# Window sums from four products of 128 columns, a scale at the front of the slot, and later product and side slots

**Profile.** One profiled execution on the slowest core, in us unless ns is written; L12 is line 12 of the kernel. 1 busy time (PEld: TensorE's weight loads), 2 busy tenths in 40 slices (PEclk: granted clock), 3 DMA queues, 4 the chain that ended last, 5 costly groups with the idle time before them and its releaser, 6 DMA issues.

```text
span 2160.3 us, 34936 instructions
## 1 busy us (share of the span) xinstructions
PE 2012.6 (93%) x11812; PEld 1281.8 (59%) x11903; DVE 1795.9 (83%) x3204; ACT 1600.7 (74%) x3122; POOL 682.2 (32%) x1704
## 2 busy tenths in 40 slices
PE   3889999999999999999999999999999999999876
PEld 1555566655666666665666666665566666666542
DVE  4888888897888888888888898888788888888834
ACT  3788877778777777788677888777787777788720
POOL 0122233332233333332233333333333333333332
PEclk9999999999999999999999999999999999999997
DMA  2698888776788878786678777787667877777810
GB/s 68 130 173 164 159 153 153 148 134 121 141 153 151 148 146 152 147 154 135 121 140 153 151 154 151 152 151 132 119 131 147 149 149 140 144 147 146 155 32 15
DMA packets 1083173, 297.47 MB, mean 138 GB/s; under 512 B 1068156, under 2 KB 1070684, under 8 KB 1082996
## 3 DMA queue, kind: packets, MB, share of 16 engines
q1 hardware_dynamic: 1080224, 293.94, 72.5%
q10 hardware_dynamic: 2772, 1.31, 0.2%
HBM read 18.35 MB, written 8.39 MB: 12 GB/s over the span
## 4 chain that ended last, share of the span: by engine, by line
PE 61%; DVE 18%; ACT 7%; DMA 6%; issue 6%; POOL 1%; SPq 0%; DVEq 0%; POOLq 0%; ACTq 0%
PE psS L958 18%; PE ps L1060 10%; DVE probs L706 7%; PE psO L976 7%; PE psO L978 7%; PE psO L977 7%; DMA turned_p<-split 6%; DVE split L716 5%; PE ps L1014 3%; ACT probs L461 2%; PE ps L1004 2%; PE ps L1056 2%; ACT split L472 2%; PE ps L997 1%; PE ps L1032 1%
## 5 line engine op out<-in xcount | busy, mean ns | idle before, releaser
L461 ACT ACTIVATE probs<-psS,nb,sc 128x1024 f32<-128x1024 f32 x512 | 614.8, 1201 | 235.8 <-DVE probs L706 234.2
L706 DVE TENSOR_SCALAR_CACHE_REDUCE probs<-psS,nsc 128x1024 bf16<-128x1024 f32 x512 | 655.0, 1279 | 146.2 <-PE psS L958 142.8
L716 DVE SCALAR_TENSOR_TENSOR split<-probs,weight,split 128x1024 f16<-128x1024 f32 x512 | 660.0, 1289 | 27.8 <-ACT split L472 21.7
L976 PE MATMUL psO<-turned_p,vh 128*128 128x256 f16 x2048 | 558.7, 273 | 34.3 <-DMA turned_p<-split 32.3
L472 ACT ACTIVATE split<-probs,weight 128x1024 f16<-128x1024 f32 x512 | 585.4, 1143 | 5.4 <-DMA turned_p<-split 2.0
L978 PE MATMUL psO<-turned_p,vl 128*128 128x256 f16 x2048 | 558.8, 273 | 0.0
L977 PE MATMUL psO<-turned_p,vh 128*128 128x256 f16 x2048 | 558.7, 273 | 0.0
L958 PE MATMUL psS<-kh,qh 128*128 128x512 f16 x1024 | 304.9, 379 | 10.4 <-ACT probs L461 7.9
L958 PE MATMUL psS<-kh,ql 128*128 128x512 f16 x1024 | 304.6, 379 | 0.0
L958 PE MATMUL psS<-kl,qh 128*128 128x512 f16 x1024 | 304.6, 379 | 0.0
L976 PEld LDWEIGHTS psO<-turned_p,vh 128*128 128x128 f16 x2048 | 200.8, 98 | 127.0 <-ACT zg L479 36.0
(11 more groups left out here) (175 smaller groups left out, 2433.2 us busy)
## 6 DMA issues: line engine op xcount, KB each, us to landing
h<-x_in SPq DMA_DIRECT2D x32, 256.0 KB, 3.9
turned_p<-split SPq DMA_TRANSPOSE x512, 4.3
tt<-x_in SPq DMA_DIRECT2D x32, 256.0 KB, 3.8
out<-ob SPq DMA_DIRECT2D x32, 256.0 KB, 3.3
ew_s<-expert_w ACTq DMA_DIRECT2D x1, 512.0 KB
wkv_s<-l_wkvT ACTq DMA_DIRECT2D x1, 128.0 KB
bkv_s<-l_bkv_rows ACTq DMA_DIRECT2D x1, 128.0 KB
turned_p<-c_sel ACTq DMA_DIRECT2D x1, 96.0 KB
```

The lines of the kernel that those rows point to most:

```text
L461: nc.scalar.activation(probs[:, k % RP, :], bank("scores", k), ACT.Exp, scale=sc[:, :], bias=nb[:, t % 2, g:g + 1], accum_out=rowsum[:, t ...
L706: v.tensor_scalar(probs[:, k % RP, 0:KG // 2].bitcast(bf16), bank("scores", k), nsc[:, :], None, ALU.mult, ALU.min, accum_out=nb[:, t % 2, ...
L716: v.scalar_tensor_tensor(split[:, k % RH, 1, :], probs[:, k % RP, :], weight[:, t % 2, g:g + 1], split[:, k % RH, 0, :], ALU.mult, ALU.sub ...
L976: mm(dst, vh[:, kt, :], high, start=(kt == 0), stop=False)
```

**Old kernel.**

| what | value |
|---|---|
| time, median of 3 runs | 2164.01 us |
| profiled execution, its own time | 2162.18 us |
| its span | 2160.3 us |
| TensorE matmul busy | 2012.6 us (93%) |
| VectorE busy | 1795.9 us (83%) |
| ScalarE busy | 1600.7 us (74%) |
| GpSimd busy | 682.2 us (32%) |
| granted TensorE clock, mean | 0.991 |

**Reference program.**

```python
# B = 4, S = 4096, D = 128, bs = 256, halo = 255, W = bs + 2 * halo
k_pad = jnp.pad(k, ((0, 0), (halo, halo), (0, 0)));  v_pad = ...
k_win = k_pad[:, idx, :]; v_win = v_pad[:, idx, :]   # the block with 255 tokens on either side
attn = jnp.einsum('bnqh,bnkh->bnqk', q_blk, k_win) * scale
out = jnp.einsum('bnqk,bnkh->bnqh', attn, v_win)
```

**Change tried.**

- The two token masks are joined: `v3` holds for each tile of 128 tokens v itself and a masked v in which only the block's first token (even tiles) or last token (odd tiles) is kept. GpSimd makes it in one operation instead of two, after two small operations at the start that build the mask.
- TensorE makes four products of 128 columns for a block: the first key's, the two that sum over all tokens, and the last key's.
- VectorE adds the sum over all tokens into two windows and copies it into the third, and then subtracts the last key's product from the window behind and the first key's from the window ahead. Between the two it waits for its own `window_step`.
- The scale of the window (`scale_window`) stands at the front of ScalarE's slot 12 instead of at its back.
- The products with the values, the values' projection and the side work begin one slot later; the queries' projection too (`QUERY_LEAD` 7 to 6). `turn_gates` and `store_gates` go from slot 14 to 15.
- On VectorE `split_low` goes ahead of `invert_total`; on GpSimd `join_sums` goes ahead of `side`.

```diff
-    PV_START = 11
-    SIDE_START = 27
+    PV_START = 12
+    SIDE_START = 28
-    KEY_LEAD, QUERY_LEAD = 2, 7
-    VALUE_SLOT, STAT_SLOT, GROUP_SLOT, NORM_SLOT = 5, 1, 3, 5
+    KEY_LEAD, QUERY_LEAD = 2, 6
+    VALUE_SLOT, STAT_SLOT, GROUP_SLOT, NORM_SLOT = 6, 1, 3, 5
...
             def mask_edges(m):
                 pool.wait_ge(l1_kv_stored, 2 * m + 2)
-                for s in (0, 1):
-                    last = nc.gpsimd.tensor_tensor(v3[:, :, 2 * s, :], v3[:, :, 1, :],
-                                                   edges[:, s, :].unsqueeze(2).to_broadcast([P, 4, P]), ALU.mult)
-                last.then_inc(edges_masked, 1)
+                nc.gpsimd.tensor_tensor(v3[:, :, 1, :], v3[:, :, 0, :],
+                                        edges[:, 0, :].unsqueeze(2).to_broadcast([P, 4, P]), ALU.mult).then_inc(edges_masked, 1)
...  GpSimd, loop over slots
+                if slot in TOTAL_AT:
+                    join_sums(TOTAL_AT[slot])
                 if slot in SIDE_AT:
                     side(*SIDE_AT[slot])
-                if slot in TOTAL_AT:
-                    join_sums(TOTAL_AT[slot])
...  ScalarE
-                if has(n, 2):
-                    if j == 12:
-                        scale_window(n - 2, min(n, NALL))
-                    if j == 14:
+                    if j == 15:
                         store_gates(n - 3)
             for slot in range(END):
+                if slot in SIDE_AT and SIDE_AT[slot][1] == 12 and has(SIDE_AT[slot][0], 2):
+                    scale_window(SIDE_AT[slot][0] - 2, min(SIDE_AT[slot][0], NALL))
                 if slot - DELAY in SCORE_AT:
                     split_high(*SCORE_AT[slot - DELAY])
...  VectorE, add_windows (ps0 holds: all tokens, first key, last key)
-                first = ring_slot(m, i)
-                if first + 1 < WR:
-                    have = mst[:, first:first + 2, :].rearrange("p a n -> p (a n)")
-                    v.tensor_tensor(have, ps0[:, 0:2 * P], have, ALU.add)
-                ...
-                v.tensor_copy(mst[:, ring_slot(m, i + 2), :], ps0[:, 2 * P:3 * P]).then_inc(window_added, 1)
+                if m % NCH == 0 and i == 0:
+                    v.tensor_copy(own, every)
+                elif ring_slot(m, i) + 1 < WR:
+                    have = mst[:, ring_slot(m, i):ring_slot(m, i) + 2, :]
+                    v.tensor_tensor(have, every.unsqueeze(1).to_broadcast([P, 2, P]), have, ALU.add)
+                else: ...
+                v.tensor_copy(ahead, every).then_inc(window_step, 1)
+                dve.wait_ge(window_step, 2 * m + i + 1)
+                if m % NCH or i:
+                    v.tensor_tensor(behind, behind, last_key, ALU.subtract)
+                v.tensor_tensor(ahead, ahead, first_key, ALU.subtract).then_inc(window_added, 1)
...  VectorE, loop over slots
+                if slot - DELAY in SCORE_AT:
+                    split_low(*SCORE_AT[slot - DELAY])
                 if slot - 1 in TOTAL_AT:
                     invert_total(TOTAL_AT[slot - 1])
-                if slot - DELAY in SCORE_AT:
-                    split_low(*SCORE_AT[slot - DELAY])
...  TensorE, l1_block
-                for u in range(2):
-                    last = mm(ps0[:, 0:3 * P], k3[:, 2 * i + u, :],
-                              v3[:, 2 * i + u, :, :].rearrange("p a n -> p (a n)"), start=(u == 0), stop=(u == 1))
+                first, second = 2 * i, 2 * i + 1
+                mm(ps0[:, P:2 * P], k3[:, first, :], v3[:, first, 1, :], start=True, stop=True)
+                mm(ps0[:, 0:P], k3[:, first, :], v3[:, first, 0, :], start=True, stop=False)
+                mm(ps0[:, 0:P], k3[:, second, :], v3[:, second, 0, :], start=False, stop=True)
+                last = mm(ps0[:, 2 * P:3 * P], k3[:, second, :], v3[:, second, 1, :], start=True, stop=True)
```

More of the change, by code:

```diff
@@ L121, in conv_attn_hybrid_kernel @@
         k3 = sb("k3", [P, 4, P])
-        v3 = sb("v3", [P, 4, 3, P])
+        v3 = sb("v3", [P, 4, 2, P])
         mst = sb("mst", [P, WR, P])
@@ L163, in conv_attn_hybrid_kernel @@
         offset_made, scaled, norm_turned, normed = (sem(n) for n in ("offset_made", "scaled", "norm_turned", "normed"))
+        edge_step, window_step = sem("edge_step"), sem("window_step")
         centred, centred_stored = sem("centred"), sem("centred_stored")
@@ L402, in _ @@
             pool.wait_ge(consts_loaded, CONSTS)
+            nc.gpsimd.tensor_tensor(edges[:, 0, :], edges[:, 0, :], edges[:, 1, :], ALU.mult).then_inc(edge_step, 1)
+            pool.wait_ge(edge_step, 1)
+            nc.gpsimd.tensor_scalar(edges[:, 0, :], edges[:, 0, :], -1.0, 1.0, ALU.mult, ALU.add).then_inc(edge_step, 1)
+            pool.wait_ge(edge_step, 2)
             pool.wait_ge(consts_made, 6)
@@ L737, in l1_keys_values @@
                                 bkv1_s[:, 0:P].unsqueeze(1).to_broadcast([P, 2, P]), ALU.add)
-                v.tensor_tensor(v3[:, 2 * i:2 * i + 2, 1, :], kv[:, :, P:2 * P],
+                v.tensor_tensor(v3[:, 2 * i:2 * i + 2, 0, :], kv[:, :, P:2 * P],
                                 bkv1_s[:, P:2 * P].unsqueeze(1).to_broadcast([P, 2, P]), ALU.add).then_inc(l1_kv_stored, 1)
@@ L746, in add_windows @@
                     dve.wait_ge(window_added, 2 * m + i)
+                every, first_key, last_key = (ps0[:, part * P:(part + 1) * P] for part in range(3))
+                behind, own, ahead = (mst[:, ring_slot(m, i + part), :] for part in range(3))
                 if m % NCH == 0 and i == 0:
[L748 to L751, removed]
-                first = ring_slot(m, i)
-                if first + 1 < WR:
-                    have = mst[:, first:first + 2, :].rearrange("p a n -> p (a n)")
-                    v.tensor_tensor(have, ps0[:, 0:2 * P], have, ALU.add)
-                else:
-                    for part in (0, 1):
-                        have = mst[:, ring_slot(m, i + part), :]
-                        v.tensor_tensor(have, ps0[:, part * P:(part + 1) * P], have, ALU.add)
-                v.tensor_copy(mst[:, ring_slot(m, i + 2), :], ps0[:, 2 * P:3 * P]).then_inc(window_added, 1)
+                    v.tensor_copy(own, every)
+                elif ring_slot(m, i) + 1 < WR:
+                    have = mst[:, ring_slot(m, i):ring_slot(m, i) + 2, :]
+                    v.tensor_tensor(have, every.unsqueeze(1).to_broadcast([P, 2, P]), have, ALU.add)
+                else:
+                    v.tensor_tensor(behind, every, behind, ALU.add)
+                    v.tensor_tensor(own, every, own, ALU.add)
+                v.tensor_copy(ahead, every).then_inc(window_step, 1)
[3 more added lines that the diff above has]
+                v.tensor_tensor(ahead, ahead, first_key, ALU.subtract).then_inc(window_added, 1)
             def l1_residual(m):
```

**Estimate beforehand.** The prediction took TensorE to bound the kernel where the change acts. It summed 2164 - 17 (block sums) - 5 (waits) + 4 (image changes) + 3 (fill and drain) = 2149 us, range 2136 to 2164.

**After the run.** The kernel now needs 0.59% more time.

The changed kernel takes 2176.08 us (median of 4 runs, 2174.41 to 2178.20) against 2163.89 us for the kernel before: ratio 1.0059, 95% interval 1.0047 to 1.0070. It is slower, by about 12 us.

The account below looks back on a forecast made before the run.

Parts of the forecast that it names:

- TensorE bounds the kernel, so a term of its own work is worth nearly its full length: From 1600 to 2000 us TensorE's matmuls are busy 391.67 of 400 us, so its savings should count nearly in full.
- The products a slot later absorb VectorE's 1.2 us a chunk, so it leaves the path: In slots 10 and 11, products about 4 us later outweigh VectorE's about 1.2 us delay, giving back perhaps 5 us.
- The saving on TensorE's side of the sum: Block sums as four 128-column products: 1.03 us instead of 1.29, saving 17 us over 64 blocks, or 27 us.
- The moved slots: Work one slot later: perhaps 5 us given back in steady stretches, about 3 us added to filling and draining.
- The 4 us that VectorE's added work was to cost at the changes of image: At the three changes of image, where VectorE and ScalarE set the pace, the change costs about 4 us.
- The moved scale and GpSimd's order: GpSimd and the moved scale were said only to relieve waits of a microsecond, with no term in the sum.
- The rival: VectorE's later minimum holds up the score banks every chunk; its 36 us land on the path: 2186 us; slower 0.09.

**Why the prediction was wrong.**

The kernel was forecast at 2149 us and took 2176.08.

**The main cause.** The change adds two subtractions of 128 columns to VectorE in each of 64 blocks. With the wait in front of them they hold VectorE for 0.51 us a block, 33 us in all, in slots where VectorE runs nearly without a gap. With them left out the changed kernel took 2153.5 us, 22.6 us less, at the same mean granted clock (0.987). Put into the kernel before on its own, the new block sums made it 22.7 us slower (2185.9 against 2163.2 us), in spite of TensorE's saving. The loss is seen on TensorE as a wait for ScalarE's copy of the value products, 53.8 us in the changed kernel: the copy stands behind an exponential in ScalarE's queue, and this queue has waited for VectorE's minimum of the scores. With the copy ahead of that exponential the changed kernel, subtractions and all, took 2154.7 us, and the wait was 14.4 us. So the loss needed both, VectorE's added work and the place of the copy.

**"TensorE bounds the kernel, so a term of its own work is worth nearly its full length": this step failed.** It rested on 391.67 busy us of 400 in a steady stretch. That share is an average over slots of two kinds. In slots with expert products VectorE has room (15.6 of 18 us busy from 1214 to 1232 us). In the six short slots at the end of a chunk, where the block products lie, it has next to none (17.4 of 18 us busy from 1192 to 1210 us, and 16.5 of 17 us in the kernel before). TensorE shows as busy all 18 us there, and loses afterwards what it gained, at the next hand-over. The short products save 0.40 us a block, 26 us in all; two kernels that differ by these products, their mask and the form of VectorE's additions, with the same number of VectorE instructions and no subtractions, took 2157.4 and 2153.5 us. So 26 us of TensorE's work were worth 3.9 us. The Trainium skill ("Perfetto Trace Analysis", Optimization Strategy) says that a kernel may have several regimes with a different most-contended engine in each. This case agrees by what the runs cost and gained, with regimes that alternate within each chunk of about 60 us; by busy time alone TensorE leads in both stretches (18.0 and 17.9 of 18 us).

**"The products a slot later absorb VectorE's 1.2 us a chunk, so it leaves the path": this step failed as well.** The added work was sized well (0.56 us a block forecast, 0.51 us measured). The slot did take the transposes out of TensorE's way: 32.3 us of waits for them before, none in the list after. But the slot was added to one wait of the value products only. They also wait for the copy, which moves with them. It stood behind an exponential before as well, and the row scales, which wait for VectorE too, are now in its slot. That second wait was 2.0 us before and became 26.2 us by the moved slots alone, 40.6 with the short products and 53.8 with the subtractions. The chain of waits of the kernel before showed only the transpose at this place: a chain names what came last and not what came second.

**The saving on TensorE's side of the sum** was put at 17 us from the values' projection, 0.256 us for a product of 128 columns; a product here took 0.222 us, and the outer bound of 27 us was the better size. This didn't decide the sum, since little of this work was on the path.

**The moved slots**, forecast at -5 us of waits and +3 us of fill and drain, gave -5.8 us on their own. The sum is near, but by luck, since both terms were too small. In the profiled executions (spans of 2160.3 and 2157.0 us), by the starts of ScalarE's copies, filling lost 6.3 us up to the fifth chunk and draining 2.8 us, and the chunks between gave back 12.4 us. Part of what is lost may be the clock: with the moved slots the mean was 0.97 from 90 to 360 us, and 0.99 before. The 4 us that VectorE's added work was to cost at the changes of image were not tried apart; the copies' starts in the changed kernel show no more loss there than in the chunks between.

**The moved scale and GpSimd's order**, put at nothing: with the scale back at the end of its slot the changed kernel took 2177.7 us, no difference. GpSimd's order was not tried apart.

**The rival**, 2186 us with VectorE's 36 us on the path, had the right engine: about 22.6 of the 33 us landed on the path. It had the way to TensorE wrong, for it named the score banks, and the waits for these grew by only 5.0 us (7.9 to 12.9), those for the copy by 51.8. It should have had far more than its chance of 0.09, since the chain of waits already ran through VectorE's window copy in the slots that were to be made longer.

Left open: of the 22.6 us that the subtractions cost, 13.2 are seen in the wait for the copy (53.8 us against 40.6); the rest is spread over waits that no run set apart, such as 6.0 us more for the score banks (12.9 against 6.9).

**What to carry to other kernels.**

Look for the pace of the slots in which a change acts, not of the stretch: an engine that is 98% busy over 400 us can still be the second one in just those slots. Work moved off the busiest engine onto its neighbour paid nothing here, where the neighbour had no gap in the same slots. And where an instruction has several waits, slack given to the last one alone is worth no more than the distance to the second; look up where that second one stands in its own engine's queue, as moving it forward may be worth more (21 us here) than the change itself.

**What the runs showed of the hardware.**

GpSimd's small multiplication that makes the weights of a row (128x4) took 1.22 us in the kernel before and 0.27 us after, with the same operands. In the kernel before (ns: shortest, median, longest):

```profile
L337 POOL TENSOR_SCALAR weight<-rescale,inverse x128: 270/1220/1277, 61.2 to 2040.3; 128x4 f32<-128x4 f32 x128
```

In the changed kernel, where VectorE makes the inverse behind its `split_low` and not ahead of it:

```profile
L338 POOL TENSOR_SCALAR weight<-rescale,inverse x128: 268/269/273, 60.6 to 2054.7; 128x4 f32<-128x4 f32 x128
```

In the one place looked at before, the multiplication started beside a `split_low` and ended 0.14 us after it (VectorE 1192.68 to 1193.94 us, GpSimd 1192.86 to 1194.08 us). The Trainium skill ("SBUF — State Buffer", SBUF: two separate sides) says that VectorE, in an instruction with two inputs in SBUF, and GpSimd, in one that reads SBUF, exclude each other from a shared pair of ports for a whole instruction. `split_low` reads two SBUF tensors, and the trace agrees: 1.22 us beside it, 0.27 us clear of it. The shorter multiplication bought nothing at that place: it now starts later, and ScalarE's split waits 93.7 us in all for the weights, 0.6 us before. That wait is as long without the subtractions (96.6 us, at 2153.5 us) and with the old products (95.5 us, at 2157.4 us), so it isn't what made the changed kernel slower.

Four fp32 products of 128 columns with a new weight load each start 0.222 us apart, against 0.256 us for eight such products in the values' projection.
